# Lookup-weight test on ScalarE by low halves, transposes in fp32 with the rounding constant taken off on the way out, and a written-out step order, in an eight-core audio tower

## The diff under test

The lookup weights' copies are bf16 instead of fp16. ACT tests a piece by summing the absolute int16 values of the low halves of its fp32 words, in place; POOL's 16 subtractions (`weight_rest`) are gone. In the ternary layer DVE no longer subtracts MAGIC (`quantised` is gone, and the second pass of `quantise_x`); PE transposes the fp32 tiles that still hold it, and ACT subtracts it while it copies the transposes out of the banks. An fp32 transpose of a 250-token step needs two banks where bf16 needed one, so Qp is cut into two steps. `plan` and its table are replaced by `ORDER`, one list of steps for each engine, walked as written; for inexact weights the steps of the last stage are sorted stream by stream.

```diff
-        w2_16 = sb("w2_16", [P, FC, D], fp16)
+        w2_16 = sb("w2_16", [P, FC, D], bf16)
-            def sum_rest(m, i):
+            def sum_low_halves(m, i):
                 piece = PIECES * (m - 3) + i
-                act.wait_ge(rest_pool, 2 * (piece + 1))
-                A(stage[:, i % 2, :], stage[:, i % 2, :], ACT.Abs, accum_out=inexact[:, piece:piece + 1]).then_inc(inexact_act, 1)
+                act.wait_ge(w16_act, piece + 1)
+                low = stage[:, i % 2, :].bitcast(i16).rearrange("p (n two) -> p n two", two=2)[:, :, 0]
+                A(low, low, ACT.Abs, accum_out=inexact[:, piece:piece + 1]).then_inc(inexact_act, 1)
-            def weight_rest(m, i, half):
-                piece = PIECES * (m - 3) + i
-                pool.wait_ge(w16_act, piece + 1)
-                part = slice(half * PIECE // 2, (half + 1) * PIECE // 2)
-                copy = (w1_16 if m == 3 else w2_16[:, :, :]).rearrange("p a n -> p (a n)")[:, i * PIECE:(i + 1) * PIECE]
-                G.tensor_tensor(stage[:, i % 2, part], stage[:, i % 2, part], copy[:, part], ALU.subtract).then_inc(rest_pool, 1)
...
             def transpose_xq(b, j):
-                    last = tr(bankb[n][:, k * P:k * P + TK], zq[b][:, j, k * P:(k + 1) * P], identb[0:TK, 0:TK])
+                    last = tr(bank[n][:, k * TK:(k + 1) * TK], zX[b][:, j, k * P:(k + 1) * P], ident[0:TK, 0:TK])
             def copy_xq(b, j):
-                A(xq[b][:, :, j * TK:(j + 1) * TK], src, ACT.Copy).then_inc(xq_act[b], 1)
+                A(xq[b][:, :, j * TK:(j + 1) * TK], src, ACT.Identity, bias=magic[:, 1:2]).then_inc(xq_act[b], 1)
...
-            def quantised(b, j):
-                for half in range(2):
-                    take(q_act[b])
-                    V.tensor_scalar(pq[b][:, half * 1024:(half + 1) * 1024], pbuf[b][j][:, half * 1024:(half + 1) * 1024], MAGIC, None, ALU.subtract)\
-                        .then_inc(pq_dve[b], 1)
...
+            def transpose_p(b, j, half):
+                pe.wait_ge(q_act[b], 2 * j + half + 1)
+                for g in range(2):
+                    n = OWN[b][g]
+                    claim(n, (pt_act[b], 4 * j + 2 * half + g + 1))
+                    for k in range(KC):
+                        f = FC // 2 * half + KC * g + k
+                        last = tr(bank[n][:, k * TK:(k + 1) * TK], pbuf[b][j][:, f * P:(f + 1) * P], ident[0:TK, 0:TK])
+                    last.then_inc(pt_ps[b], 1)
...
+            def copy_pt(b, j, half):
+                for g in range(2):
+                    done = 4 * j + 2 * half + g + 1
+                    act.wait_ge(pt_ps[b], done)
+                    src = bank[OWN[b][g]][:, 0:KC * TK].rearrange("p (k n) -> p k n", k=KC)
+                    f = FC // 2 * half + KC * g
+                    A(pT[b][:, f:f + KC, 0:TK], src, ACT.Identity, bias=magic[:, 1:2]).then_inc(pt_act[b], 1)
...
+ORDER = {
...
+    PE: """
...
+        C.1.13 SUM.1.12 C.1.14 SUM.1.13 C.1.15 SUM.1.14 SUM.1.15 WF GU.0.1.3 Y.1.0 Y.1.1 Qp.0.0.0 Qp.0.0.1 Dn.0.0 Qp.0.1.0 Qp.0.1.1 Dn.0.1 A_t.1.0 A_t.1.1
...
+    DVE: """
...
+        SC.1.28 SC.1.29 SC.1.30 SC.1.31 SC.1.32 Gl.0.0 WN GU.0.1.1 WF YQ.1.1 GU.0.1.2 Y.1.0 Y.1.1 A_la.1 GU.0.1.3 Gl.0.1 A_l.1 Dn.0.0 Dn.0.1 X1a.0 GU.1.0.0
...
```

More of the change, by code:

```diff
@@ L13 @@
 SP, PE, ACT, DVE, POOL = "sync", "tensor", "scalar", "vector", "gpsimd"
-AFTER, BESIDE = "after", "beside"
 OWN = (range(0, 4), range(4, 8))
@@ L36, in step_table @@
[L36 to L135, removed]
-                (DVE, 1.5, only_if(b == 0, ("TAB",))), (ACT, 1.2), (POOL, 6, BESIDE, (DVE, ("KV", b, j)), only_if(j, ("KP", b, 0))),
-                banks={banks_of_b[k]: (("KV", b, j), DVE), banks_of_b[k + 1]: (("KV", b, j), DVE)})
-            add(("KP", b, j), (DVE, 0.8, ("KV", b, j)))
[L139 to L142, removed]
-        add(("A1", b), (DVE, 2.5, ("KP", b, 0), ("KP", b, 1)), (PE, 0.7), banks={banks_of_b[0]: (("Qv", b, 0), DVE)})
-        for j in range(2):
-            add(("O", b, j), (PE, 3.43, ("Qv", b, 0), ("Qv", b, 1), only_if(b == 0, ("WO",))), (DVE, 1.4, (POOL, ("X1", b))),
-                banks={banks_of_b[j]: (("O", b, j), DVE)})
-        add(("X2a", b), (DVE, 0.5, ("O", b, 0), ("O", b, 1)), (POOL, 2.5))
-        add(("X2", b), (DVE, 1.2, ("X2a", b), ("O", b, 0), ("O", b, 1), ("LOOKUP",)))
-        for h in range(2):
-            add(("X2_t", b, h), (PE, 0.5, ("X2", b)), (ACT, 0.5), (DVE, 0.6), banks={banks_of_b[h]: (("X2_t", b, h), DVE)})
-        for g in range(8):
-            add(("H", b, g), (SP, 0, only_if(g, (PE, ("H", b, g - 1))), ("LOOKUP",)), (PE, 1.72, ("X2_t", b, 0), ("X2_t", b, 1)),
-                (ACT, 1.1, only_if(g > 1, (POOL, ("H", b, g - 2)))), (DVE, 0.35, only_if(g > 1, (PE, ("Y2", b, g - 2)))), (POOL, 1.15),
-                banks={banks_of_b[2 + g % 2]: (("H", b, g), ACT)})
-            add(("Y2", b, g), (SP, 0, only_if(g, (PE, ("Y2", b, g - 1))), ("LOOKUP",)), (PE, 1.72, ("H", b, g)),
-                banks=None if g else {banks_of_b[0]: (("OUT", b, 0), DVE), banks_of_b[1]: (("OUT", b, 1), DVE)})
-        for j in range(2):
-            add(("OUT", b, j), (DVE, 0.7, ("Y2", b, 7)), (SP, 0))
-    last_in_slot = {}
-    load_before = ("T_in", 0)
-    for m in range(5):
-        for i in range(4):
-            s = i if m < 3 else i % 2
-            add(("WL", m, i), (SP, 3.3, (AFTER, load_before), last_in_slot.get(s)))
-            load_before = ("WL", m, i)
-            last_in_slot[s] = ("WT", m, i) if m < 3 else ("WK", m, i)
-    round_before = None
-    for m in range(3):
-        for i in range(4):
-            add(("WA", m, i), (ABS_ON[m][i], 1.95 if ABS_ON[m][i] == ACT else 2.3, ("WL", m, i)))
-            add(("WT", m, i), (DVE, 1.25, ("WM", m)), (ACT, 2.1))
-            if round_before:
-                for e in (DVE, ACT):
-                    units[("WT", m, i), e][2].append((round_before, e))
-            round_before = ("WT", m, i)
-        add(("WM", m), (PE, 0.15, *[("WA", m, i) for i in range(4)]), (DVE, 0.6), banks={2: (("WM", m), DVE)})
-    for m in (3, 4):
-        for i in range(4):
-            add(("WC", m, i), (ACT, 1.85, ("WL", m, i), ("WT", 2, 3)))
-            for h in range(2):
-                add(("WP", m, i, h), (POOL, 2.5, ("WC", m, i)))
-            add(("WK", m, i), (ACT, 1.95, ("WP", m, i, 0), ("WP", m, i, 1)))
-    add(("WN",), (DVE, 0.1, ("WK", 4, 3)))
-    add(("WF",), (PE, 0.2, ("WN",)), (DVE, 0.3), (SP, 3), banks={2: (("WF",), DVE)})
-    add(("WI",), (SP, 5, (PE, ("F_z", 1, 0)), (PE, ("F_z", 1, 1))))
-    add(("WO",), (SP, 3, ("SUM", 1, 15), ("SC", 1, steps)))
-    add(("TAB",), (SP, 0, ("WF",)))
-    add(("LOOKUP",), (SP, 0, ("WF",)))
-    table = {}
-    for unit, (us, data, order, banks) in units.items():
-        data = {(s, e) for s, which in data for e in (engines[s] if which is None else [which])}
-        table[unit] = (us, data, data | {u for u in order if u in units}, banks)
-    return table
@@ L198 @@
-ONE_BY_ONE = ("WC", "WP", "WK", "T_s", "T_n", "T_v", "T_e", "T_h", "F_z", "F_p", "F_b", "F_d", "F_e", "F_f",
-              "A_t", "GU", "Qb", "X_t", "KV", "A1", "Qv", "O", "Y")
-SIGNAL_US, WINDOW_US = 0.2, 0.3
-def plan(steps):
-    table = step_table(steps)
-    followers = {u: [] for u in table}
-    for u, (_, _, before, _) in table.items():
-        for v in before:
-            followers[v].append(u)
-    way = {}
-    pend = {u: len(f) for u, f in followers.items()}
-    ends = [u for u in table if not pend[u]]
-    while ends:
-        u = ends.pop()
-        way[u] = table[u][0] + SIGNAL_US + max([way[f] for f in followers[u] if u in table[f][1]], default=0)
-        for v in table[u][2]:
-            pend[v] -= 1
-            if not pend[v]:
-                ends.append(v)
-    for u in way:
-        way[u] += URGENT.get(u[0][:2], 0)
-    pend = {u: len(table[u][2]) for u in table}
-    ready, done, free = {u: NOT_BEFORE.get(u[0][:2], 0.0) for u in table}, {}, dict.fromkeys((SP, PE, ACT, DVE, POOL), 0.0)
-    freed_by = {}
-    can = [u for u in table if not pend[u]]
-    order = []
-    while can:
-        starts = []
-        for u in can:
-            holders = [freed_by[n] for n in table[u][3] if n in freed_by]
-            if all(h in done for h in holders):
-                starts.append((max([free[u[1]], ready[u]] + [done[h] for h in holders]), u))
-        first, chosen = min(starts, key=lambda s: s[0])
-        start, u = max(((t, v) for t, v in starts if t <= first + WINDOW_US and v[1] == chosen[1]), key=lambda s: way[s[1]])
-        free[u[1]] = start + table[u][0]
-        done[u] = free[u[1]] + SIGNAL_US
-        freed_by.update(table[u][3])
-        can.remove(u)
-        order.append(u)
-        for f in followers[u]:
-            if u in table[f][1]:
-                ready[f] = max(ready[f], done[u])
-            pend[f] -= 1
-            if not pend[f]:
-                can.append(f)
-    return order
@@ new lines @@
+ORDER = {
+    SP: """
```

(68 more changed lines are left out.)

62 lines of the change are left out of this document (21 added, 41 removed), and 5 rows, old and new, of the table STAGES.

## The computation

```python
h = tok_attention(x)                                # softmax(q k) v over 512x512 channels
h = h + selective_scan(layernorm(h))                # 16 states per channel, 250 steps in time
h = h + bitlinear_ffn(layernorm(h))                 # below
h = h + cosine_attention(layernorm(h), W_in, W_out) # column gate from K*V, rotary
h = h + lookup_ffn(layernorm(h), W1, W2)            # below

def bitlinear(x, w):                                # gate, up and down of bitlinear_ffn
    xn = rmsnorm(x)
    scale = 127.0 / clip(max(abs(xn), -1), 1e-5)    # per token
    xq = clip(round(xn * scale), -128, 127) / scale
    ws = 1.0 / clip(mean(abs(w)), 1e-5)
    wq = clip(round(w * ws), -1, 1) / ws
    return einsum('bsd,hd->bsh', xq, wq)

def lookup_ffn(x, W1, W2):                          # W = ternary * 2^-e, drawn so
    h = x @ W1.T
    q = clip(round(h / 0.1), -32768, 32767)
    return gelu(q * 0.1) @ W2.T
```

## The kernel as it stood

| | before |
|---|---|
| time, median of 3 (lowest to highest) | 435.13 us (434.83 to 435.26) |
| the profiled execution: time, span of its slowest core | 435.49 us, 433.3 us |
| busy over the span: PE, DVE, ACT, POOL | 321.8, 298.6, 231.9, 206.9 us |
| window 70 to 110 us (40 us): PE, DVE, POOL busy | 28.16, 38.29, 32.46 us |
| window 150 to 200 us (50 us) | 28.83, 46.73, 35.57 us |
| window 200 to 245 us (45 us) | 28.68, 41.92, 35.51 us |
| window 245 to 290 us (45 us) | 29.77, 34.10, 24.16 us |
| window 290 to 320 us (30 us) | 30.00, 20.90, 16.51 us |
| window 320 to 360 us (40 us) | 37.97, 17.32, 20.52 us |

### One profiled run, no edit

How to read it: one execution, slowest core, us unless ns; L and a number is a source line. 1 busy time by engine, 2 the same in 40 slices (tenths; PEclk the granted TensorE clock), 3 DMA queues, 4 the chain that set the end, 5 groups by cost and what they waited for, 6 DMA issues and landing times. The chain is left out here.

```text
span 433.3 us, 4242 instructions; the slowest of 8 cores (425.8 to 433.3 us)
## 1 busy us (share of the span) xinstructions
PE 321.8 (74%) x1304; PEld 183.4 (42%) x1304; DVE 298.6 (69%) x446; ACT 231.9 (54%) x382; POOL 206.9 (48%) x310
## 2 busy tenths in 40 slices
...
GB/s 184 347 186 200 188 3 97 0 95 197 2 196 192 98 0 2 0 0 98 97 2 97 98 98 194 95 2 0 0 2 0 2 1 2 0 1 2 2 1 100
DMA packets 6662, 31.12 MB, mean 72 GB/s; under 512 B 876, under 2 KB 1376, under 8 KB 3818
## 3 DMA queue, kind: packets, MB, share of 16 engines
...
...
## 5 line engine op out<-in xcount | busy, mean ns | idle before, releaser
L675 PE MATMUL bank<-bc,pick 96*128 96x250 bf16 x96 | 21.0, 310 | 46.7 <-DVE sbuf L1155 34.4
L706 PE MATMUL bank<-sbuf,ident 128*128 128x500 f32 x96 | 55.3, 708 | 0.0
L1388 POOL TENSOR_TENSOR sbuf<-sbuf 128x500 f32<-128x500 f32 x24 | 33.7, 1428 | 37.6 <-DVE sbuf L1146 24.5
L1388 POOL TENSOR_TENSOR sbuf<-s1buf,sbuf 128x500 f32<-128x500 f32 x24 | 31.0, 1320 | 34.3 <-DVE s1buf L1146 17.5
L1162 DVE TENSOR_TENSOR_SCAN sbuf<-bank,sbuf 128x500 f32<-128x500 f32 x32 | 37.8, 1185 | 0.5 <-DVE tbuf L1211 0.4
L675 PEld LDWEIGHTS bank<-bc,pick 96*128 96x128 bf16 x96 | 7.7, 106 | 69.7 <-DVE sbuf L1155 44.9
L1396 POOL TENSOR_SCALAR rB<-mv 125x2 f32<-125x2 f32 x10 | 3.2, 320 | 61.2 <-DVE mv L1095 60.8
L1155 DVE TENSOR_TENSOR sbuf<-sbuf,bank 128x500 f32<-128x500 f32 x48 | 31.0, 646 | 1.7 <-PE bank L675 1.7
L706 PEld LDWEIGHTS bank<-sbuf,ident 128*128 128x128 f32 x96 | 20.2, 232 | 15.6 <-issue 15.0
L706 PE MATMUL bank<-wout,ident 128*128 128x500 f32 x32 | 19.4, 739 | 7.6 <-DVE wout L1155 7.6
L1162 DVE TENSOR_TENSOR_SCAN sbuf<-wout,sbuf 128x500 f32<-128x500 f32 x16 | 23.8, 1490 | 0.4 <-DVE tbuf L1211 0.2
...
## 6 DMA issues: line engine op xcount, KB each, us to landing
...
```

Of the source, the lines that this page charges most:

```text
L675: last = mm(bank[n][:, k * SEQ:(k + 1) * SEQ], one_hot, bc[b][:, :], start=True, stop=True)
L706: last = mm(bank[YBANK][:, 0:2 * SEQ], ident[:, :], sx_pairs[slot // 2][:, :, k, :], start=i % GROUPS + k == 0, stop=i % GROUPS == GROUPS ...
L1388: G.tensor_tensor(sx[step % SLOTS].rearrange("p (s n) -> p s n", s=2), dtu[b][:, c, :].unsqueeze(1).to_broadcast([P, 2, SEQ]), bb[:, 2 * g ...
```

## Timing with the edit

The kernel now needs 6.9% less time.

The kernel after takes 405.39 us (median of 4 runs, fastest 404.2), against 435.19 us before: ratio 0.9308, 95% interval 0.9287 to 0.9329, so 29.8 us or 6.9% faster. The forecast was 425.5 us with a range of 416 to 432 us. In one run of four of this kernel (422.9 us), of the low-half test alone (422.0 us) and of both changes in the old order (445.9 us) the cores of one die ran longer at a lower granted clock; the medians given count these runs, the ratios leave them out.

The account below looks back on a forecast made before the run. DVE was taken as nearly full until stream 1's scan ends, then a latency chain, then PE full. Summed: 4.9 + 3 + 2 + 5.5 - 1.8 - 1 - 3 = 9.6 us off 435.1, about 425.5 us, range 416 to 432.

Parts of the forecast that it names:

- the mechanism of the collisions: DVE passes stretch beside POOL's subtractions: the MAGIC pair took 4.93 us beside two, 1.26 us with POOL elsewhere.
- what else stretched in stream 1's scan: Other scan rounds that met POOL's subtractions should give back about 3 us, an estimate.
- Moving gate work of stream 0 behind the scan: Two passes of stream 0's GU and maxima move behind stream 1's scan, about 2 us gained.
- The pair of MAGIC subtractions in the last scan rounds: DVE's pair inside the last scan rounds, stretched beside POOL, disappears altogether: 4.9 us gained.
- The chain from the scan to stream 1's first transposes: Stream 1's statistics and quantise_x, without POOL's four subtractions and the second rounding pass: about 5.5 us gained.
- its giveback of about 4: Smaller copies may expose 1 us; stream 0's last gate step and down products may hold A_t back about 3 us.
- The feared way to a slower kernel: A_t waits behind stream 0's quantisation, transposes and Dn.0.1, PE clock low, ACT starves scan: about 438 us; slower 0.05.
- The closing part: PE, full from about 290 us to the end, pays about 1.8 us more for stream 1's four halves transposed in fp32.

## Looking back

### Why the prediction was wrong

The forecast was 9.6 us off and 29.8 us came. The main cause is DVE's time in stream 1's scan: on the slowest core that scan is 21.8 us shorter, where 9.9 us had been put down for it (ahead of the two scans 3.9 us were gained, between the scan and stream 1's first transposes 3.6, from there to the end 0.6). The gain has two roots of about equal size. One is POOL's 16 subtractions: with only the low-half test in their place, in the old order, the kernel took 420.8 us against 435.5 (14.8 us), and with 16 such subtractions put back into the new kernel 417.1 against 405.4 us (11.7 us). The other is the step order: with both changes to the work but the old order the kernel took 425.8 us, 20 us more than with the new (15.6 us by the medians of the cores). The two overlap with the cost of the fp32 transposes, which the old order shows and the new one hides, so they do not add up to the whole exactly.

- **The direction and the mechanism of the collisions were right.** It was said that DVE passes stretch while POOL subtracts. With only the test moved off POOL and the order kept, one pair in `quantise_x` of stream 0 fell from 4.57 to 0.88 us, that of stream 1 from 4.69 to 1.00 us. The Trainium skill's page "SBUF — State Buffer", section "Who interferes with whom", says that DVE and GpSimd share a pair of SBUF ports as an exclusive lock, taken by `tensor_scalar` in a two-port mode and contended for by DVE operations with two SBUF inputs, and that `tensor_reduce` never contends on trn2. By that rule, the traces agree: pairs of one `tensor_scalar` ranged from 0.88 to 4.58 us and scan passes with both inputs in SBUF from 1.17 to 3.01 us, while a pair of reductions took 1.26 to 1.27 us and scan passes with the decay in a bank 1.16 to 1.20 us, whatever POOL did.
- **The step that failed most: what else stretched in stream 1's scan, beyond one pair of MAGIC subtractions, was put at 3 us in all.** That was an estimate with no row behind it. Stream 0's own `quantise_x` (scaling and rounding of its rows) stood in the scan and took 12.4 us before and 3.8 us after: 8.6 us in one place. With the subtractions gone but the order kept it took 8.7 us, so they account for 3.7 us; 0.7 us is the pass that no longer exists, and about 4.2 us come from its new place, where POOL's scan products do not run beside it. Moving it back by two rounds in the new kernel cost 3.7 us. The test alone took 8.5 us off the scan in all.
- **Moving gate work of stream 0 behind the scan was counted as two passes, 2 us.** The new list moves three gate steps and four maxima: three times 0.67 and 0.73 us, four times 0.67 us and some small ones, about 7 us of DVE. Put back, they cost 7.9 us, 2.6 us of it a wait for ACT that putting them back made.
- **The pair of MAGIC subtractions in the last scan rounds, 4.9 us, was right in the kernel before but is not additive.** The stretch in it belongs to POOL, and it took 1.28 us with the test alone. The fp32 transposes alone took 8.4 us off the scan, the test alone 8.5, both 12.8 us in the old order. Of the scan's 21.8 us on the slowest core, `quantise_x` is 8.6, that pair 4.9, the gate work some 7.3, and about 1 is left for the scan passes, net of new idle times.
- **The chain from the scan to stream 1's first transposes was forecast at 5.5 us less its giveback of about 4, and 3.6 us came.** The test alone shortened it by 7.0 us, and stream 0's transposes and down products, which stand ahead of stream 1's transposes, gave back 3.4 of these. Both terms were of the right kind, the first a little small. The feared way to a slower kernel came true in one half: stream 1's `quantise_x` ended at 246.5 us, but its transposes began at 250.5 us, behind stream 0's down product. The other half, a low clock, did not: it was granted 1.00 there, and that down product took 3.67 us, against 6.44 us at 0.50 with both changes in the old order.
- **The closing part, from stream 1's first transposes to the end, where PE is full, was to be 1.8 us longer, and is not.** The fp32 transposes do cost: 2.7 us alone, and 2.4 us added to the test, where PE is busy for 143.9 instead of 141.4 us of this part (medians of the cores; the transposes of stream 1's quantised rows are in it too, which the forecast left out). In the kernel after PE is busy just as long, but idle for 9.0 us instead of 11.8. In the kernel before, bf16 transposes and all, it was busy for 143.8 us: over the first 20 us of the part the granted clock was 0.84, where it is 1.00 after. So a slow start has gone as the dearer transposes came. No run isolates the clock or the order here.
- **The start was left out.** Stream 0's scan begins 4.3 us earlier in the new order (70.2 to 65.9 us), and in all kernels with that order (65.9 to 67.2 us), in none with the old (70.2 to 71.2 us). In the trace, the rounding pass of the up weights that stood just ahead of the first scan pass, 2.18 us, is done earlier, and so is the rest of that work. No run undid that alone, so that this is the cause is read from the trace and not shown.
